# Causal attention and a ternary feed-forward on one core: rebuilt first and last stretch, and exponentials written in place

**Trace summary.** The page is one execution under the profiler, slowest core; times in us unless marked ns, Lnnn a source line. Parts: engine busy times, 40 slices in busy tenths (PEclk is TensorE's granted clock), DMA queues, the critical chain, the costliest instruction groups (busy, mean ns, idle before and its releaser), DMA issues.

```text
span 674.1 us, 13134 instructions
## 1 busy us (share of the span) xinstructions
PE 551.7 (82%) x4902; PEld 278.6 (41%) x4902; DVE 478.7 (71%) x1045; ACT 582.1 (86%) x510; POOL 242.8 (36%) x297
## 2 busy tenths in 40 slices
PE   5358898887769988998989978998999886976674
PEld 2123444322324533544344534543346453543363
DVE  3968888759816568886796688799786457534667
ACT  0056979999899999999999999999999999999611
POOL 2335614413624304435166303634563122211521
PEclk9687999998879998999999999999999988997979
DMA  6136421510053101234034102413332000110110
GB/s 249 38 74 124 60 52 33 119 37 1 25 134 63 32 2 48 55 56 110 10 87 110 32 9 56 73 51 74 88 71 57 17 26 17 33 25 9 30 20 31
DMA packets 100015, 37.69 MB, mean 56 GB/s; under 512 B 86896, under 2 KB 99312, under 8 KB 99696
## 3 DMA queue, kind: packets, MB, share of 16 engines
q1 hardware_dynamic: 98944, 33.57, 22.6%
q10 hardware_dynamic: 1008, 3.28, 1.3%
HBM read 11.67 MB, written 4.19 MB: 24 GB/s over the span
## 4 chain that ended last, share of the span: by engine, by line
PE 36%; ACT 22%; issue 16%; DVE 14%; POOL 9%; DMA 1%; SPq 1%; ACTq 0%; POOLq 0%; DVEq 0%
PE attended L609 12%; ACT probs L535 10%; ACT capped L527 9%; PE scores L587 8%; PE side L689 5%; PE side L625 4%; PE side L675 4%; POOL probs L504 4%; POOL qk_parts L478 3%; DVE qk_parts L798 2%; POOL inv_std L484 1%; PE side L637 1%; ACT hidden L546 1%; DVE h_parts L855 1%; PE side L645 1%
## 5 line engine op out<-in xcount | busy, mean ns | idle before, releaser
L527 ACT ACTIVATE capped<-scores 128x1024 f32<-128x1024 f32 (+1 forms) x300 | 293.1, 1054 | 51.8 <-PE scores L587 51.7
L535 ACT ACTIVATE probs<-capped 128x2048 f32<-128x2048 f32 (+2 forms) x160 | 289.9, 1812 | 0.2
L609 PE MATMUL attended<-probs,values 128*32 128x256 f32 (+3 forms) x1856 | 163.6, 456 | 31.6 <-POOL probs L504 18.0
L587 PE MATMUL scores<-qT,kT 64*128 64x256 f16 (+3 forms) x928 | 114.6, 310 | 41.5 <-ACT capped L527 34.2
L504 POOL TENSOR_SCALAR_AFFINE_SELECT probs<-probs 128x512 f32<-128x512 f32 x128 | 91.1, 729 | 139.4 <-ACT probs L535 139.4
L484 POOL TENSOR_TENSOR inv_std<-var_eps,minus_half 128x1 f32<-128x1 f32 x64 | 40.1, 629 | 206.1 <-DVE var_eps L729 205.7
L478 POOL TENSOR_TENSOR qk_parts<-qk_norm,qk_parts 128x512 f16<-128x512 f32 x64 | 82.7, 1299 | 66.0 <-DVE qk_parts L798 66.0
L587 PEld LDWEIGHTS scores<-qT,kT 64*128 64x128 f16 x928 | 32.2, 95 | 161.0 <-ACT capped L527 118.7
L609 PEld LDWEIGHTS attended<-probs,values 128*32 128x32 f32 x1856 | 46.2, 112 | 93.7 <-issue 34.2
L625 PE MATMUL side<-w_qkT,xT 128*128 128x512 f32 x128 | 68.3, 662 | 11.3 <-DVE values L754 11.3
L675 PE MATMUL side<-x1T,w1T 128*128 128x128 f16 x1024 | 67.9, 225 | 6.1 <-DMA x1T<-x_parts 2.9
(11 more groups left out here) (64 smaller groups left out, 539.9 us busy)
## 6 DMA issues: line engine op xcount, KB each, us to landing
xT<-in_xT SPq DMA_DIRECT2D x16, 256.0 KB, 3.0
x_res<-in_x SPq DMA_DIRECT2D x32, 128.0 KB, 2.0
out<-y_out SPq DMA_DIRECT2D x32, 128.0 KB, 1.7
hidden<-in_W1T ACTq DMA_DIRECT2D x1, 1024.0 KB, 7.8
hidden<-in_W2T ACTq DMA_DIRECT2D x1, 1024.0 KB, 10.1
qT<-qk_parts SPq DMA_TRANSPOSE x38, 2.8
kT<-qk_parts SPq DMA_TRANSPOSE x38, 2.8
w_qkT<-in_w_qkT ACTq DMA_DIRECT2D x1, 512.0 KB, 3.7
```

The costliest lines, as they stand in the source:

```text
L527: act.activation(capped[:, c:c + 2 * w].rearrange("p (a c) -> p a c", a=2), scores[:, n % 2, :, 0:w], ACT.Tanh, scale=1.0 / (SOFTCAP * HEA ...
L535: act.activation(probs[:, k % PROBS, 0:n], capped[:, c:c + n], ACT.Exp, scale=SOFTCAP).then_inc(probs_ready, 1)
L587: ins = pe.matmul(scores[:, n % 2, bank, off:off + width], kT[r:r + 64, k_slot(b, kt // 4), hp, (kt % 4) * P:(kt % 4 + 1) * P], qT[r:r + 6 ...
L609: ins = pe.matmul(attended[32 * h:32 * h + 32, u % ATTENDED, q:q + width], values[:, value_slot(b * TILES + kt), head * HEAD_VALUES:head * ...
```

**Old kernel.**

| | before |
| --- | --- |
| time, median of 3 runs | 677.96 us (674.57 to 678.58) |
| the profiled execution: its own time | 675.78 us |
| the profiled execution: its span | 674.1 us |
| mean granted clock of TensorE in it | 0.941 |
| ScalarE (ACT) busy | 582.1 us, 86% |
| TensorE (PE) busy | 551.7 us, 82% |
| VectorE (DVE) busy | 478.7 us, 71% |
| GpSimd (POOL) busy | 242.8 us, 36% |

**Computes.**

```python
q, k, v = (split_heads(x @ w.T) for w in (w_q, w_k, w_v))
q, k = rms_norm(q), rms_norm(k)
scores = jnp.einsum('bhqd,bhkd->bhqk', q, k) / jnp.sqrt(jnp.float32(dk))
scores = jnp.tanh(scores / SOFTCAP) * SOFTCAP            # SOFTCAP = 50
scores = jnp.where(causal[None, None], scores, -jnp.inf)
y = jnp.einsum('bhqk,bhkd->bhqd', jax.nn.softmax(scores, axis=-1), v)
x = _layernorm(x + y.transpose(0, 2, 1, 3).reshape(B, S, D) @ w_o.T)
h = jax.nn.gelu(jnp.einsum('bsd,fd->bsf', x, _ternary(W1)) + b1, approximate=False)
x = _layernorm(x + jnp.einsum('bsf,df->bsd', h, _ternary(W2)) + b2)
```

**Patch.**

- Tanh writes into the ring `probs`, now of five places of 2048 columns, and the exponential works in place there; `capped` is gone. Tanh of a step waits for the `av` job of five steps before; previously the exponential waited for the `av` job of three steps before its own step, and tanh for a free place in `capped`.
- Start: tiles 0 and 1 are projected first. ScalarE squares them (`s0`), squares and copies tiles 2 and 3 (`qkb:2 qkb:3`), and makes the high halves of tile 0 (`ha`). Pair 0 has a chain of its own on VectorE (`qr`, `tm` for tile 0, `tx` for tile 1), which also makes the low halves of tile 1 (`ll`). Pair 0, and of pair 1 the first four heads, are turned by TensorE transposes (`pq`) in place of DMA.
- The chunks of the last batch are (0, 512), (768, 256), (512, 256) in place of four chunks of 256; the last chunk does its diagonal step first.
- End: tiles 24 to 27 have one Gelu batch in place of two. Tiles 28 and 29 have their first feed-forward product ahead of the last attention steps. For tiles 30 and 31 ScalarE empties the side banks (`yt`, `xp`, `f1a`, `f1b`), with bias and Gelu in one operation; x1 is turned by TensorE (`xp`). For tiles 28 to 31 ScalarE makes the high half of the hidden values (`sh`) and VectorE the low half.
- The lists of all engines are new throughout.

The diff, cut to its core:

```diff
-PROBS = 3
+PROBS = 5
...
-CHUNKS = [[(0, 256), (256, 256), (512, 512)], [(0, 512), (512, 512)], [(0, 512), (512, 512)], [(256, 256), (768, 256), (512, 256), (0, 256)]]
-
-
-def steps_of(q0, nq):
+CHUNKS = [[(0, 256), (256, 256), (512, 512)], [(0, 512), (512, 512)], [(0, 512), (512, 512)], [(0, 512), (768, 256), (512, 256)]]
...
-        return steps
+        return steps[-1:] + steps[:-1] if diagonal_first else steps
...
-         for s, (groups, masks) in enumerate(steps_of(q0, nq))]
+         for s, (groups, masks) in enumerate(steps_of(q0, nq, (b, q0, nq) == (BATCH - 1, *CHUNKS[-1][-1])))]
...
 PE_ORDER = """
-hs qka:1 qkb:1 qka:0 qkb:0 qka:2 qkb:2 qka:3 qkb:3 v:1 v:0 v:2 qka:4 qkb:4 qka:5 qkb:5 v:3 sc:0:0 sc:0:1 v:4 sc:1:0
-sc:1:1 v:5 sc:2:0 tm1:0 sc:2:1 sc:3:0 av:0 sc:3:1 fin:0 av:1 fin:1 av:2 fin:2 sc:4:0 sc:4:1 sc:5:0 qka:6 qkb:6 qka:7
...
-sc:157:1 sc:158:0 av:155 sc:158:1 fin:39 sc:159:0 av:156 yt:28 yt:29 sc:159:1 fin:40 av:157 wo:28 fin:41 wo:29 av:158
-av:159 fin:42 fin:43 f1a:28 yt:30 yt:31 f1b:28 wo:30 wo:31 f1a:29 f1b:29 f2a:28 f2b:28 f1a:30 f1b:30 f1a:31 f1b:31
-f2a:29 f2b:29 f2a:30 f2b:30 f2a:31 f2b:31
...
+qka:0 qkb:0 qka:1 qkb:1 qka:2 qkb:2 qka:3 qkb:3 pq:0 pq:1 pq:2 sc:0:0 sc:0:1 pq:3 v:0 v:1 v:2 v:3 sc:1:0 sc:1:1 qka:4
+sc:2:0 qkb:4 qka:5 sc:2:1 qkb:5 sc:3:0 av:0 sc:3:1 qka:7 qkb:7 v:4 pq:4 qka:6 qkb:6 sc:4:0 sc:4:1 v:5 sc:5:0 v:6 av:1
+sc:5:1 fin:0 sc:6:0 sc:6:1 av:2 sc:7:0 sc:7:1 sc:8:0 fin:1 v:7 hs sc:8:1 av:3 sc:9:0 fin:2 av:4 av:5 sc:9:1 sc:10:0
+fin:3 sc:10:1 av:6 sc:11:0 av:7 fin:4 yt:0 sc:11:1 av:8 av:9 fin:5 tm1:0 wo:0 sc:12:0 sc:12:1 av:10 sc:13:0 yt:1 fin:6
...
+f1a:28 fin:37 sc:156:1 f1b:28 sc:157:0 av:154 av:155 sc:157:1 f1a:29 sc:158:0 f1b:29 av:156 sc:158:1 sc:159:0 fin:38
+sc:159:1 av:157 av:158 av:159 fin:39 yt:30 yt:31 wo:30 wo:31 f2a:28 f2b:28 f2a:29 f2b:29 xp:30 f1a:30 xp:31 f1b:30
+f1a:31 f1b:31 f2a:30 f2b:30 f2a:31 f2b:31
...
+qr:0 qkb:0 hsum qr:1 ra:0 rb:0 tm:0 qkb:1 tx:0 hi:0:2 ll:2 hi:0:3 ll:3 rd:1 pq:0 pq:1 pq:2 ra:1 pq:3 v:0 v:1 rb:1 v:2
+v:3 tm:1 hi:1:0 hi:1:1 hi:1:2 hi:1:3 qkb:4 qkb:5 sq:2 rd:2 ra:2 qkb:7 v:4 pq:4 rb:2 tm:2 hi:2:0 cp:0 qkb:6 hi:2:1 sq:3
+rd:3 cp:1 hi:2:2 ra:3 rb:3 v:5 v:6 fin:0 hi:2:3 cp:2 tm:3 hi:3:0 fin:1 cp:3 hi:3:1 hi:3:2 hi:3:3 v:7 hs fin:2 cp:4
...
+l1:28 f2b:27 wo:29 cp:37 l2:27 l1:29 f1a:28 fin:37 f1b:28 f1a:29 f1b:29 cp:38 fin:38 cp:39 fin:39 sp:28 sp:29 wo:30
+wo:31 l1:30 l1:31 f2b:28 f2b:29 l2:28 l2:29 sp:30 sp:31 f2b:30 l2:30 f2b:31 l2:31
...
+
+ACT_FIRST = """
+s0:0 s0:1 qkb:2 qkb:3 ha:0 ha:1
+"""
+
+
 GELUS = {25: [0, 1, 2, 3], 55: [4, 5, 6, 7], 65: [8, 9, 10, 11], 95: [12, 13, 14, 15], 105: [16, 17, 18, 19], 135:
-         [20, 21, 22, 23], 139: [24, 25], 153: [26, 27], 160: [28, 29, 30, 31]}
+         [20, 21, 22, 23], 146: [24, 25, 26, 27]}
+
+
+ACT_LAST = """
+ge:28 sh:28 ge:29 sh:29 yt:30 yt:31 xp:30 f1a:30 xp:31 f1b:30 sh:30 f1a:31 f1b:31 sh:31
+"""
...
+TAIL = POSTS - 2
+ACT_SPLITS = POSTS - 4
+
+
+def drained_by_act(kind, a):
+    return kind == "qkb" and a[0] in (2, 3) or kind in ("yt", "xp", "f1a", "f1b") and a[0] >= TAIL
...
-        capped = sb("capped", [P, 2 * 2048 + 1024])
...
             def cap(k, g):
                 n = FIRST_GROUP[k] + g
                 w = STEPS[k][2][g][0]
-                before = [m for m in range(k) if capped_at(m) == capped_at(k)]
-                if before:
-
-                    act.wait_ge(probs_ready, before[-1] + 1)
+                if k >= PROBS and g == 0:
+
+                    act.wait_ge(attend_done, k - PROBS + 1)
                 act.wait_ge(scores_ready, n + 1)
-                c = capped_at(k) + group_column(k, g)
-                act.activation(capped[:, c:c + 2 * w].rearrange("p (a c) -> p a c", a=2), scores[:, n % 2, :, 0:w],
+                c = group_column(k, g)
+                act.activation(probs[:, k % PROBS, c:c + 2 * w].rearrange("p (a c) -> p a c", a=2), scores[:, n % 2, :, 0:w],
                                ACT.Tanh, scale=1.0 / (SOFTCAP * HEAD_DIM ** 0.5)).then_inc(capped_ready, 1)
 
             def exponentials(k):
-                if k >= PROBS:
-                    act.wait_ge(attend_done, k - PROBS + 1)
                 act.wait_ge(capped_ready, FIRST_GROUP[k + 1])
-                c, n = capped_at(k), step_columns(k)
-                act.activation(probs[:, k % PROBS, 0:n], capped[:, c:c + n], ACT.Exp,
-                               scale=SOFTCAP).then_inc(probs_ready, 1)
-
-            for k in range(len(STEPS) + 1):
-                for g in range(STEP_GROUPS[k] if k < len(STEPS) else 0):
+                place = probs[:, k % PROBS, 0:step_columns(k)]
+                act.activation(place, place, ACT.Exp, scale=SOFTCAP).then_inc(probs_ready, 1)
+
+            def gelu(i):
+                wait_drained(act, "f1b", i)
+                h = hidden[:, i % HIDDEN].rearrange("p f t -> p (f t)")
+                act.activation(h, h, ACT.Gelu).then_inc(gelu_done, 1)
+
+            for kind, a in tokens(ACT_FIRST):
+                if kind == "ha":
+                    j, = a
+                    high, _, norm = part_views(0, j)
+                    act.wait_ge(linked, LINKED_TO["tm", (0,)])
+                    act.activation(high, norm, ACT.Copy).then_inc(first_high, 1)
+                    continue
+                g, = a
+                p, t = divmod(g, 2)
+                bank = side[SIDE["qkb", a] % SIDE_BANKS]
+                act.wait_ge(side_filled, filled("qkb", g))
+                ins = act.activation(qk_norm[:, p, t, :], bank[:, :], ACT.Square)
+                if kind == "s0":
+                    ins.then_inc(squared, 1)
+                else:
+                    act.activation(qk_raw[:, p, t, :], bank[:, :], ACT.Copy).then_inc(act_drained, 1)
+
+            for k in range(len(STEPS)):
+                for g in range(STEP_GROUPS[k]):
                     cap(k, g)
                     if g == 0 and k:
                         exponentials(k - 1)
                         for i in GELUS.get(k, ()):
-                            act.wait_ge(side_drained, drained("f1b", i))
-                            h = hidden[:, i % HIDDEN].rearrange("p f t -> p (f t)")
-                            act.activation(h, h, ACT.Gelu).then_inc(gelu_done, 1)
+                            gelu(i)
             exponentials(len(STEPS) - 1)
-            for i in GELUS.get(len(STEPS), ()):
-                act.wait_ge(side_drained, drained("f1b", i))
-                h = hidden[:, i % HIDDEN].rearrange("p f t -> p (f t)")
-                act.activation(h, h, ACT.Gelu).then_inc(gelu_done, 1)
+
...
+                elif kind == "sh":
+                    if i >= TAIL:
+                        act.wait_ge(act_drained, ACT_DRAINS["f1b", a])
+                    else:
+                        act.wait_ge(gelu_done, GELU_ORDER.index(i) + 1)
+                    act.wait_ge(side_filled, filled("f2b", split_before(i)))
+                    act.activation(h_parts_of(i)[:, 0, :], hidden[:, i % HIDDEN].rearrange("p f t -> p (f t)"), ACT.Copy,
+                                   scale=h_scale[:, 4:5]).then_inc(high_split, 1)
+                else:
+                    bank = side[SIDE[kind, a] % SIDE_BANKS]
+                    act.wait_ge(side_filled, filled(kind, i))
+                    if kind == "yt":
+                        act.wait_ge(side_filled, filled("wo", i - 2))
+                        act.activation(yT[:, i % 2].rearrange("p k c -> p (k c)"), bank[:, 0:DIM], ACT.Copy)\
+                            .then_inc(act_drained, 1)
+                    elif kind == "xp":
+                        act.wait_ge(side_filled, filled("f1b", i - 2))
+                        act.activation(x1T[:, i % 2].rearrange("p k c -> p (k c)"),
+                                       bank[:, :].bitcast(FP16)[:, 0:2 * DIM], ACT.Copy).then_inc(act_drained, 1)
+                    else:
+
+                        act.wait_ge(h_split, i - HIDDEN + 1)
+                        for f in range(FT // 2):
+                            ft = f + FT // 2 * (kind == "f1b")
+                            ins = act.activation(hidden[:, i % HIDDEN, ft, :], bank[:, f * P:(f + 1) * P], ACT.Gelu,
+                                                 bias=b1_col[:, ft:ft + 1])
+                        ins.then_inc(act_drained, 1)
 
         @block.tensor
         def _(pe):
-            pe.wait_ge(consts, 4)
...
             def wait_turned(u):
 
                 b, q0, nq, hg = UNITS[u]
-                tiles = range((q0 + nq) // P)
-                if u < HGS:
+                if b == 0 and u < HGS:
+                    wait_drained(pe, "pq", hg)
+                elif b == 0 and u == HGS:
+                    wait_drained(pe, "pq", HGS)
+                elif b == 0 and u < 2 * HGS:
                     pe.wait_ge(first_turned[hg], 64)
-                if hg == 0:
-                    for t in tiles:
-                        if not (b == 0 and t < 2):
-                            pe.wait_ge(part_turned[t], 32 * (b if t < 2 else b + 1))
```

(163 more changed lines are left out.)

237 lines of the change are left out of this document (115 added, 122 removed).

**Effect.** The edit saved 3.5% of the run time.

| | before | after |
| --- | --- | --- |
| time, median of 4 runs each | 676.97 us (674.57 to 678.58) | 652.81 us (652.27 to 655.1) |
| ratio, 95% interval | | 0.9652 (0.9613 to 0.9692) |
| span of the profiled execution | 674.1 us | 650.5 us |
| first tanh of scores begins | 38.87 us | 24.57 us |
| last exponential ends | 633.92 us | 619.18 us |

The kernel is faster by 24.2 us in the medians, and by 23.6 us in the spans of the two profiles.

A forecast was written before the change was run, and what follows sets the result against it. The prediction took ScalarE to bound the middle, so gains could come only at the ends: 677.96 less 10 (start), 10 (end) and 2.5 (table loads) gives about 655 us, range 643 to 667.

The forecast's parts named there:

- First tanh near 24 us: Start: projection 3.5 us, squares to Newton steps 5, scaling and splitting 5, transposes and copies 3; first tanh 15 us earlier.
- Net 10 us at the start: Start: first tanh 15 us earlier, less some 5 us of added ScalarE starving, leaves 10 us gained.
- the term of 5 us: Start, after four short units: ScalarE starves some 5 us more, as the second pair follows on a full VectorE.
- The ring of five places: Middle: working in place in the ring only moves a wait already covered, so it was given nothing.
- 10 us at the end: Tail behind the last exponential: 30 us instead of 40, with two tiles left and work moved to ScalarE.
- The 3.38 us of TensorE per tile: Tail before: feed-forward of each of the four tiles 28 to 31 read as taking 3.38 us of TensorE.
- Two table loads, 2.5 us: End: one fewer Gelu batch drops two table loads of 1.28 us, 2.5 us gained.
- The way to slower: Middle 500 us: new order feeds ScalarE worse, 94% busy instead of 99%, costing 26 us, 682 us total; chance slower 0.04.

**Why the prediction was right, and where a step of it failed.**

The prediction was 655 us in a range of 643 to 667, from 10 us at the start, 10 at the end and 2.5 for table loads. Measured were 652.81 us, 24.2 less than before (ratio 0.9652, 0.9613 to 0.9692). The main cause is that ScalarE, which is busy 97 to 100 of every 100 us in the middle, begins with the scores 14.3 us earlier (24.57 against 38.87 us) and that 8.9 us less time follows its last exponential (31.32 against 40.18 us). With the start of before put back the kernel took 667.4 us, 14.6 more; with the end of before put back it took 668.65 us, 15.8 more, of which about 10.3 belong to the end. That the sum came within 2.2 us is in part luck: the start was put 3.1 us too low, the end 1.1 too high, and a loss of 1.0 us in the middle was not in it.

- **First tanh near 24 us: the changes named are there, but the sum hit by two errors that cancel.** It came at 24.57. The chain runs over one pair of tiles in place of two, in half passes (0.69 us in place of 1.21), and TensorE does the transposes in place of DMA. The terms counted were 16.5 us from 7.39 on; the chain took 19.0 us from 5.53 on: 5.4 of projection (3.5 counted), 4.2 to the end of the Newton steps (5), 6.0 of scaling and splitting (5), 3.4 of transposes, copies and the first scores (3). The earlier beginning, 1.9 us, was not in the prediction. In the kernel before TensorE's list begins with the product `hs`, which waits for the load of a bias; in the kernel after `hs` comes later. These lines of the timeline before show it:

```profile
6.66 0.16 DVE L873 TENSOR_REDUCE h_scale<-b_col 128x1 f32<-128x8 f32 x1 [6.66 <-DMA b_col<-in_b]
...
6.97 0.56 PE L697 MATMUL side<-h_scale,ones 128*128 128x1 f32 x2 [6.97 <-DVE h_scale L873]
```

- **Net 10 us at the start, as ScalarE would starve 5 us more: mis-sized.** Of the 14.3 us at the first tanh 13.1 are left by the first attention step of the third chunk of queries (step 12): the term of 5 us measured 1.2. The starving came: a wait of 7.91 us for the second pair, and at step 8 only 8.3 us of the 14.3 were left. The estimate missed that the next long wait of before, 5.45 us at the third chunk, shrinks to 0.68 us in the kernel after.
- **The ring of five places, in which tanh and exponential now work, is worth nothing: this step failed.** Alone, in the kernel before, the ring is indeed worth nothing (675.32 against 676.63 us, ratio 0.9978, 0.9952 to 1.0003). But with the old buffers put back (and one attention product one place earlier, as they ask for), the kernel after took 665.11 us, 12.3 more: ScalarE waited 13.7 us for attention products (10.7 of them before step 12), against 2.1 us with the ring. With three places only 3.2 us of the start's 13.1 reach step 12. Under the old lists the wait for a free place was covered, and the prediction read it there; under the new lists the exponential of an early step stands still until a late attention product frees one of three places, and five places take that wait away. How much of the 12.3 us came by way of a lower clock (0.68 in place of 0.87 between 40 and 80 us) was not separated. Ring and new start give one gain together; their two losses when undone, 12.3 and 14.6 us, are not to be added. Whether other lists could have started as early with three places was not tried.
- **10 us at the end: nearly right, 8.9 us.** Two causes were named, fewer tiles behind the last attention and work moved to ScalarE and TensorE. With only the second undone (VectorE empties all side banks and makes both halves, DMA turns x1) the kernel took 658.31 us, 5.5 more, and the tail was 36.70 us. About half of the 5.5 us, by an estimate from the rows, is the clock: after TensorE had idled for 2.86 us the last two products took 3.57 and 3.20 us in place of 1.91 each. What is left, 3.5 us (40.18 to 36.70), is put down to the last batch's new order of tiles and steps by subtraction alone; the old tail measured between 38.65 and 40.18 us in the four kernels that have it, so that part is 2.0 to 3.5 us. The 3.38 us of TensorE per tile that the prediction read, and did not use in its sum, was one tile's second product alone, at a lowered clock; the other three in that tail took 1.91 each.
- **Two table loads, 2.5 us: right.** With the end of before, the way from step 102 to the last exponential took 3.0 us longer, 2.6 of them two loads of 1.28 us. By the Trainium skill (ScalarE: Activation LUTs, section "What ACT_TABLE_LOAD costs") a load takes about 1283 ns, and the trace agrees with a mean of 1283 ns. The same section adds a drain of about 1380 ns to each switch; at the switch behind the last exponential the trace shows none, and the measurement decides; these lines of the timeline of the kernel after follow each other without a gap:

```profile
617.27 1.91 ACT L573 ACTIVATE probs<-probs 128x2048 f32<-128x2048 f32 x1
619.20 1.28 ACT L578 ACT_TABLE_LOAD   x1
620.49 1.06 ACT L578 ACTIVATE hidden<-hidden 128x1024 f32<-128x1024 f32 x1
```

- **The way to slower, worse feeding in the middle: it came, but small.** The fear was that the new lists feed ScalarE worse between the ends. The lead went from 13.1 us at step 12 to 14.5 at step 78 and to 12.1 at step 120, the first of the last batch, with two waits of 2.47 us in sum near 331 us.

The parts add up in the profiles: 13.1 by step 12, less 1.0 to step 120, 2.6 from there to the last exponential's end (the two table loads), 8.9 in the tail, together 23.6 us, the difference of the spans.

**What to carry to other kernels.**

Where one engine is saturated in the middle, count the idle time before its first and behind its last piece of work. Here that time came off the total nearly one for one (of 14.3 us at the first tanh 12.1 were left at the last batch), and a later start was not caught up by anything. A buffer whose depth is worth nothing under one order of work can be what another order stands on, so undo it in the new kernel too before calling it worthless. Work that other engines do behind the bottleneck's last instruction can go to the bottleneck engine itself, as it has nothing else left to do there; here that was worth 5.5 us, about half of it by way of the clock.

**What the runs showed of the hardware.**

TensorE's granted clock differed between kernels whose lists are the same up to step 100: 0.87 in the kernel after and 0.74 in the one with the old end between 40 and 80 us, and the second reached step 12 3.2 us later. With the old buffers, where TensorE and ScalarE wait for each other, it was 0.68 in that stretch, and an attention product of 16 matmuls took 1.51 us at 62.05 us where the same product took 0.86 at 60.67 in the kernel after. Whether the stalls lowered the clock or the clock lengthened the stalls was not separated, and what sets the clock in the equal stretches was not found. The new tail also begins at the lower of the two clock levels, 1.2 in place of 2.4 GHz: from 617 to 630 us, behind waits of TensorE of 1.52 and 1.38 us for ScalarE (at 613.67 and 616.38 us), the granted clock was 0.50, and the 8 matmuls of the output projection of tiles 30 and 31 took 3.75 us on the chain, where 4 such matmuls took 1.11 us at 73.64 us at a clock of 1.00.
